# Units of 512 tokens with the leftovers as one more unit, and the first pair loaded in three pieces

**Trace summary.** How to read it: one execution, slowest core, us unless ns; L and a number is a source line. 1 busy time by engine, 2 the same in 40 slices (tenths; PEclk the granted TensorE clock), 3 DMA queues, 4 the chain that set the end, 5 groups by cost and what they waited for, 6 DMA issues and landing times.

```text
span 997.6 us, 24821 instructions
## 1 busy us (share of the span) xinstructions
PE 913.8 (92%) x9384; PEld 643.3 (64%) x9384; DVE 844.8 (85%) x1462; ACT 863.5 (87%) x2709; POOL 614.1 (62%) x477
## 2 busy tenths in 40 slices
PE   0647888999999999999999999999999999999985
PEld 0226655767776777777677777677777776677762
DVE  6698999999999999999999999999989887754442
ACT  0745987899999999899999999899999999899981
POOL 0443546666676767576666667567666766666762
PEclk9976999999999999999999999999999999999997
DMA  9751022132323223232322323132010111111111
GB/s 272 194 147 48 1 81 88 57 104 65 112 79 91 84 84 101 68 112 79 91 84 84 103 66 112 57 113 84 30 57 29 57 49 37 57 36 50 57 57 55
DMA packets 49079, 80.65 MB, mean 81 GB/s; under 512 B 5568, under 2 KB 48704, under 8 KB 48832
## 3 DMA queue, kind: packets, MB, share of 16 engines
q1 hardware_dynamic: 48960, 79.06, 25.9%
HBM read 40.51 MB, written 38.54 MB: 79 GB/s over the span
## 4 chain that ended last, share of the span: by engine, by line
PE 74%; DVE 10%; ACT 6%; POOL 5%; issue 1%; SPq 1%; DMA 1%; POOLq 0%; ACTq 0%
PE tm L425 21%; PE tm L420 9%; PE tp L437 8%; PE hl L357 6%; PE tm L414 5%; PE hl L320 4%; PE tp L444 3%; PE hl L362 3%; PE hl L380 3%; PE hl L375 3%; POOL ge_lo L638 2%; PE hl L325 2%; PE hl L342 2%; ACT z L515 2%; DVE bn L730 2%; DVE z L874 2%
## 5 line engine op out<-in xcount | busy, mean ns | idle before, releaser
L630 POOL TENSOR_TENSOR rs<-ssq,neg_half 112x4 f32<-112x4 f32 x224 | 248.4, 1109 | 240.5 <-ACT z L515 239.6
L638 POOL TENSOR_TENSOR ge_lo<-ge,ge_hi 128x448 f16<-128x448 f32 x224 | 326.2, 1465 | 68.2 <-ACT ge_hi L545 68.0
L515 ACT ACTIVATE z<-tm 112x194 f32<-112x194 f32 x896 | 284.8, 337 | 52.2 <-PE tm L425 52.1
L874 DVE TENSOR_TENSOR z<-tm,rs 112x768 f32<-112x768 f32 x224 | 212.9, 951 | 63.6 <-POOL rs L630 63.4
L515 ACT ACTIVATION_READ_ACCUMULATOR z<-tm 112x1 f32 x896 | 191.6, 214 | 0.0
L527 ACT ACTIVATE ge<-tp,par 128x448 f32<-128x448 f32 x224 | 163.3, 729 | 17.1 <-PE tp L437 16.4
L545 ACT ACTIVATE ge_hi<-ge 128x448 f16<-128x448 f32 x224 | 174.4, 779 | 3.6
L437 PE MATMUL tp<-cst,z 112*128 112x112 f32 x896 | 130.3, 268 | 7.6 <-ACT ge L527 4.1
L437 PEld LDWEIGHTS tp<-cst,z 112*128 112x128 f32 x896 | 91.3, 142 | 49.2 <-issue 37.2
L506 ACT ACTIVATE x_hi<-X,gscale 128x448 f16<-128x448 f32 x168 | 106.4, 674 | 14.7 <-DVE gscale L831 14.7
L425 PE MATMUL tm<-w_hi,x_hi 128*112 128x192 f16 x448 | 116.2, 259 | 0.0
(11 more groups left out here) (134 smaller groups left out, 2144.9 us busy)
## 6 DMA issues: line engine op xcount, KB each, us to landing
X<-x SPq DMA_DIRECT2D x56, 448.0 KB, 3.6
out<-X SPq DMA_DIRECT2D x56, 448.0 KB, 2.7
X<-x SPq DMA_DIRECT2D x112, 112.0 KB, 3.7
out<-X SPq DMA_DIRECT2D x112, 112.0 KB, 2.8
X<-weights SPq DMA_DIRECT2D x1, 1024.0 KB, 11.5
cst<-consts SPq DMA_DIRECT2D x1, 704.0 KB, 9.6
X<-biases SPq DMA_DIRECT2D x1, 192.0 KB, 2.7
par<-params SPq DMA_DIRECT2D x1, 6.5 KB, 1.7
```

The costliest lines, as they stand in the source:

```text
L515: last = nc.scalar.activation(z[n][:, 2 * h + k, i * TW:(i + 1) * TW], tm[h][:, i, k * TW:(k + 1) * TW], ACT.Square, scale=float(C) ** -0. ...
L630: nc.gpsimd.tensor_tensor(rs[n][:, 2 * h:2 * h + 2, :], ssq[n][:, 2 * h:2 * h + 2, :], neg_half[0:TT, 0:4].rearrange("p (i k) -> p i k", i=2),
L638: nc.gpsimd.tensor_tensor(ge_lo[n][:, g % 2, PART[h], :], ge[n][:, PART[h], :], ge_hi[n][:, g % 2, PART[h], :], ALU.subtract).then_inc(s_g ...
L874: nc.vector.tensor_tensor(z[n][:, 2 * h:2 * h + 2, 0:2 * C].rearrange("p k (i o) -> p i k o", i=2), tm[h][:, :, 0:2 * TW].rearrange("p i ( ...
```

**Starting point.**

- time, median of 3: 997.18 us (997.07 to 998.17)
- profiled execution: 999.41 us, span 997.6 us
- PE (TensorE) busy: 913.8 us, 92%
- PEld (weight loads) busy: 643.3 us, 64%
- DVE (VectorE) busy: 844.8 us, 85%
- ACT (ScalarE) busy: 863.5 us, 87%
- POOL (GpSimd) busy: 614.1 us, 62%
- chain that ended last: PE 74%, DVE 10%, ACT 6%, POOL 5%
- mean granted TensorE clock: 0.978

**Computes.**

```python
v = groupnorm(x, groups=32)                # over 6 channels x 3136 positions, eps 1e-5
x = x + hadamard256(pad(v))[:192]          # a mix of channels at every position
h = groupnorm(x, groups=32)                # again, on the new x
h = W1 @ h + b1                            # 192 -> 192 at every position (token)
h = gelu(layernorm(h, g1, beta1))          # over the 192 channels, exact gelu
h = gelu(layernorm(W2 @ h + b2, g2, beta2))
x = x + W3 @ h + b3
```

**Patch.** A pair is cut into 6 units of 512 tokens, and the 64 tokens left over of each pair are gathered into one more unit of 8 x 64 tokens, which takes step 44 of now 49. The leftovers take their Hadamard product and their statistics with the last unit of their pair (`h_left`, `residual_left`), are stored to the output tensor (`save_left`), loaded back from it into the staging area (`load_left`) and split there with the scale of their own pair (`split_left`). The selector of the bias rows becomes one per pair, so that tokens of eight pairs can meet their own bias in one unit. The first pair is loaded in three pieces of one, two and three units, where it was loaded unit by unit. The constants come in two transfers. The shift of the first group norm is multiplied in fp16 halves with the fp16 Hadamard matrix. The order of work in the step of each engine is changed in places.

```diff
-U = 7
+U = 6
 N = U * PAIRS
-UT = HW // U
+UT = 512
+REM = HW - U * UT
 K = 4
...
 H_AHEAD = U + 1
-STATS_AHEAD = 2 * U + 3
-FIRST_H = {1: (7, -1), 2: (8, 9), 3: (10, -1), 4: (11, 12), 5: (13, -1)}
-FIRST_XS = {0: (-1, 7), 1: (8, 9), 2: (-1, 10), 3: (11, 12), 4: (-1, 13)}
-FIRST_STATS = {0: (42, 42), 1: (42, 54), 2: (54, 54), 3: (54, 63)}
+STATS_AHEAD = 2 * U + 2
+FIRST_H = {1: (6, -1), 2: (7, 8), 3: (9, -1), 4: (10, 11)}
+FIRST_XS = {0: (-1, 6), 1: (7, 8), 2: (-1, 9), 3: (10, 11)}
+FIRST_STATS = {0: (36, 36), 1: (36, 46), 2: (46, 46), 3: (46, 54)}
+NL = N + 1
+DPOS = 44
+LEFT_SPLIT = {DPOS - 3: (0, 1, 2), DPOS - 2: (3, 4, 5), DPOS - 1: (6, 7)}
+def unit_at(g):
+    if not 0 <= g < NL or g == DPOS:
+        return -1
+    return g - (g > DPOS)
+PIECES = ((0, 1), (1, 3), (3, 6))
+def piece_end(a):
+    return next(end - 1 for first, end in PIECES if a < end) if a < U else a
+def loads(p, u):
+    return 48 * (p + (piece_end(u) == u))
...
+        xs_hi = sb("xs_hi", [128, 3, 2 * UT + REM], F16)
...
+        ones = sb("ones", [128, PAIRS * TT], F16)
...
+            def load(a, end=None):
+                p = a // U
+                t0, u, at = a % U * UT, ((end or a + 1) - 1) % U, (p % NX) * SLOT
+                t1 = u * UT + wide(u)
+                sp.dma_start(X[:, at:at + 2 * BLK].rearrange("c (i t) -> c i t", i=2)[:, :, t0:t1],
+                             x[2 * p:2 * p + 2, 0:CA, t0:t1].rearrange("i c t -> c i t")).then_inc(s_load[u], 16)
                 for i in range(2):
-                    sp.dma_start(X[i * CC:(i + 1) * CC, at + 2 * BLK + t0:at + 2 * BLK + t0 + UT],
-                                 x[2 * p + i, CA:C, t0:t0 + UT]).then_inc(s_load[u], 16)
+                    sp.dma_start(X[i * CC:(i + 1) * CC, at + 2 * BLK + t0:at + 2 * BLK + t1],
+                                 x[2 * p + i, CA:C, t0:t1]).then_inc(s_load[u], 16)
+            def put(p, t0, t1, done):
+                at = (p % NX) * SLOT
+                sp.dma_start(out[2 * p:2 * p + 2, 0:CA, t0:t1].rearrange("i c t -> c i t"),
+                             X[:, at:at + 2 * BLK].rearrange("c (i t) -> c i t", i=2)[:, :, t0:t1]).then_inc(done, 16)
+                for i in range(2):
+                    sp.dma_start(out[2 * p + i, CA:C, t0:t1],
+                                 X[i * CC:(i + 1) * CC, at + 2 * BLK + t0:at + 2 * BLK + t1]).then_inc(done, 16)
             def store(g):
-                p, u = divmod(g, U)
-                t0, at = u * UT, (p % NX) * SLOT
                 sp.wait_ge(s_fin, 2 * (g + 1))
-                sp.dma_start(out[2 * p:2 * p + 2, 0:CA, t0:t0 + UT].rearrange("i c t -> c i t"),
-                             X[:, at:at + 2 * BLK].rearrange("c (i t) -> c i t", i=2)[:, :, t0:t0 + UT]
-                             ).then_inc(s_store, 16)
+                if g == DPOS:
+                    for i in range(2):
+                        lower = slice(i * CC, (i + 1) * CC)
+                        sp.dma_start(out[i:B:2, 0:CA, U * UT:HW].rearrange("p c t -> c p t"),
+                                     left[:, i, :].rearrange("c (p t) -> c p t", p=PAIRS)).then_inc(s_store, 16)
+                        sp.dma_start(out[i:B:2, CA:C, U * UT:HW].rearrange("p c t -> c p t"),
+                                     left[lower, 2, :].rearrange("c (p t) -> c p t", p=PAIRS)).then_inc(s_store, 16)
+                    return
...
+            def save_left(q):
+                sp.wait_ge(s_res_left, q + 1)
+                put(q, U * UT, HW, s_saved)
+            def load_left(first, end):
+                sp.wait_ge(s_saved, 48 * end)
                 for i in range(2):
-                    sp.dma_start(out[2 * p + i, CA:C, t0:t0 + UT],
-                                 X[i * CC:(i + 1) * CC, at + 2 * BLK + t0:at + 2 * BLK + t0 + UT]).then_inc(s_store, 16)
+                    lower = slice(i * CC, (i + 1) * CC)
+                    cols = slice(first * REM, end * REM)
+                    images = slice(2 * first + i, 2 * end, 2)
+                    sp.dma_start(left[:, i, cols].rearrange("c (p t) -> c p t", p=end - first),
+                                 out[images, 0:CA, U * UT:HW].rearrange("p c t -> c p t")).then_inc(s_left, 16)
+                    sp.dma_start(left[lower, 2, cols].rearrange("c (p t) -> c p t", p=end - first),
+                                 out[images, CA:C, U * UT:HW].rearrange("p c t -> c p t")).then_inc(s_left, 16)
             sp.dma_start(par[:, :], params).then_inc(s_small, 16)
             sp.dma_start(bst.rearrange("p n o -> p (n o)"), biases).then_inc(s_small, 16)
-            for g in range(U):
-                load(g)
-            sp.dma_start(cst[:, :], consts).then_inc(s_cload, 16)
+            for first, end in PIECES:
+                load(first, end)
+            sp.dma_start(cst[:, :], consts[:, 0:640]).then_inc(s_cload, 16)
+            sp.dma_start(stage[:, 7552:7552 + 640], consts[:, 640:1280]).then_inc(s_cload, 16)
             sp.dma_start(stage[:, 0:2048], weights).then_inc(s_wload, 16)
-            for g in range(U, 2 * U):
-                sp.wait_ge(s_load[g - U], 48)
-                load(g)
+            for a in range(U, 2 * U):
+                sp.wait_ge(s_load[piece_end(a - U)], 48)
+                load(a)
+            save_left(0)
             sp.wait_ge(s_wlo, 3)
-            for g in range(2 * U, 3 * U):
-                sp.wait_ge(s_load[g - 2 * U], 96)
-                load(g)
-            for g in range(N):
+            for a in range(2 * U, 3 * U):
+                sp.wait_ge(s_load[a - 2 * U], loads(1, a - 2 * U))
+                load(a)
+            for g in range(NL):
+                if g % U == U - 3 and g // U + 1 < PAIRS:
+                    save_left(g // U + 1)
                 store(g)
-                if g + NX * U < N:
+                a = unit_at(g)
+                if 0 <= a < N - NX * U:
+                    sp.wait_ge(s_store, 48 * (a + 1))
+                    sp.wait_ge(s_load[a % U], loads(a // U + NX - 1, a % U))
+                    load(a + NX * U)
+                if g == DPOS - 7:
                     sp.wait_ge(s_store, 48 * (g + 1))
-                    sp.wait_ge(s_load[g % U], 48 * (g // U + NX))
-                    load(g + NX * U)
-            sp.wait_ge(s_store, 48 * N)
+                    load_left(0, PAIRS - 1)
+                if g == DPOS - 5:
+                    load_left(PAIRS - 1, PAIRS)
+            sp.wait_ge(s_store, 48 * N + 64)
...
+            def h_left(a):
+                if not 0 <= a < N or a % U < U - 1:
+                    return
+                free("a", "b")
+                parts = [xs_at(v, a, UT + REM)[:, :, UT:UT + REM] for v in (xs_hi, xs_lo)]
+                for i in range(2):
+                    for r, part in enumerate(parts):
+                        nc.tensor.matmul(hl[:, i, 0:REM], h16[:, AA, :], part[:, i, :], start=(r == 0), stop=False,
+                                         skip_group_check=True)
+                for r, part in enumerate(parts):
+                    nc.tensor.matmul(hl[:, 0, REM:2 * REM], h16[:, CCB, :], part[:, 2, :], start=False, stop=False,
+                                     skip_group_check=True)
+                for r, part in enumerate(parts):
+                    for i in range(2):
+                        rows = slice(64 * i, 64 * i + 64)
+                        nc.tensor.matmul(hl[:, i, 0:REM], h16[rows, CA_, :], part[rows, 2, :], start=False,
+                                         stop=(r == 1), skip_group_check=True)
+                for r, part in enumerate(parts):
+                    for i in range(2):
+                        cols = slice(64 * i, 64 * i + 64)
+                        last = nc.tensor.matmul(hl[cols, 0, REM:2 * REM], h16[:, AC_, cols], part[:, i, :], start=False,
+                                                stop=(r == 1), skip_group_check=True)
+                last.then_inc(s_h_left, 1)
+                held["a"] = held["b"] = s_res_left, a // U + 1
...
+                    if n == 0 and g == DPOS:
+                        for k in range(2):
+                            at = 2 * (2 * h + k) * TT + REM
+                            nc.tensor.matmul(dst[:, i, k * TW:(k + 1) * TW], ones[rows, at:at + TT], bias_rows[0][rows, k, :],
+                                             start=(k == 0), stop=False, skip_group_check=True)
+                    else:
+                        of = a // U * TT if n == 0 else 0
+                        nc.tensor.matmul(dst[:, i, 0:2 * TW], ones[rows, of:of + TT],
+                                         bias_rows[n][rows, :, :], start=True, stop=False, skip_group_check=True)
...
                 h_c(h_unit(g, 0))
+                h_left(h_unit(g, 0))
                 gn_means(gn2_pair(g), 1)
+                gn_means(gn1_pair(g), 0)
                 group(g - 1, 1, 0)
-                gn_means(gn1_pair(g), 0)
                 transposes(g, 0, 0)
                 l3_ab(g - 2)
```

(120 more changed lines are left out.)

230 lines of the change are left out of this document (125 added, 105 removed).

**After the run.** The edit saved 4.2% of the run time.

The kernel after takes 955.52 us (953.29 to 958.38, 4 runs) against 997.67 us (997.07 to 999.67, 4 runs) before: ratio 0.9576, 95% interval 0.9546 to 0.9605, 42 us less. The profiled execution has a span of 953.6 us, where that of before had 997.6.

A forecast was written before the change was run, and what follows sets the result against it. The prediction took TensorE to bound the kernel in the steady stretch. Its terms: 997 - 54 (groups) - 5 (transposes) + 8 (leftovers' Hadamard products) + 3.5 (start) + 2 (drain) = 951.5, near 951 us, range 938 to 965.

The forecast's parts named there:

- The main cause: Whole kernel: 56 steps become 49, while a layer group costs the same with 128 tokens held as with 112.
- Seven steps fewer save 54 us of groups on TensorE: TensorE's layer groups: four a step at 1.92 us each, 28 groups removed, 54 us, all on the bound engine.
- The strongest way to slower: Group products on TensorE: 128-column loads no longer hide, spacing 0.094 becomes 0.15 us, 2.7 us a step, kernel near 1080 us.
- Transposes 5 us less, Hadamard products of the leftovers 8 us more: TensorE: fewer transposes, of 128 columns, save 5 us; eight added sets of 64-column Hadamard products cost 1 us each.
- Two terms that the forecast had at nothing: TensorE: Hadamard and last layer stream tokens, so their total stays; the first group norm's shift got no term.
- TensorE stays the bound, small waits return some us: Steady stretch: TensorE bounds at 499.67 of 500 us; VectorE gets tighter, and small waits may return some us.
- VectorE's average: VectorE in a step after: 14.8 us times 8/7, less per-step work, an estimated 16.5 of 17 us.
- 3.5 us at the start for the large last piece: Start: nine statistics blocks of about 0.6 us wait for the last piece, where three took 1.69 us; 3.5 us more.
- 2 us more for the drain: End of the kernel: longer units lengthen the drain by about 2 us.

**Why the prediction was right in its time, and where it was wrong in its reasons.**

It forecast 951 us, range 938 to 965, and 955.5 was measured, 42 us less than the 997.7 us of before.

**The main cause held.** The kernel is faster because the tokens take 49 steps instead of 56, and much of a step costs the same for 512 tokens as for 448. On TensorE, which bound the plain steps before, a layer group costs 1.77 us with 128 tokens held in the array and 1.83 with 112, and there are 28 groups fewer; the groups are 60 of the 73.6 us by which its busy time fell. A regular pair fell from 111.3 to 102.4 us. Five of them give 44.6 us; start and end together took 0.6 back of it, which leaves the 44.0 us between the two profiled spans. The new order of the calls is a small part: put alone into the kernel before, it gave 992.0 us against 999.2 for the kernel before, run beside it, a ratio of 0.992 (0.9905 to 0.9935).

**Seven steps fewer save 54 us of groups on TensorE: under-sized.** By the pair's rate 224 x 1.83 less 196 x 1.77 is 63 us; the whole execution gives 60.3. The 28 groups fewer are 51 us of it, at 1.83 us each where the forecast had 1.92; the rest is that a group itself got 0.06 us shorter. The likely reason is the weight load: one of 128 fp16 columns took 98 ns and one of 112 had taken 130, and the 0.06 us lie in two places where a load can be less hidden, before a group's first product (0.17 us instead of 0.20) and before the second of those on all 128 partitions (0.09 instead of 0.12). No run varied the load alone. The strongest way to slower in the prediction, that loads of 128 columns would stick out behind 192 moving ones and space the products 0.15 us apart, did not come: they start 0.083 us apart in both kernels (the forecast read 0.094 off the chain), and the longer loads were those of before. The Trainium skill, "TensorE: Matmul & The Clock Gate", section "Weight-path perf modes — Fast Weight Load (FWL) and DoubleRow", says that the fast load is on when the number of weights is 128 and the type is not FP32. The trace agrees: the fp16 load got shorter at 128 columns, and the fp32 loads of the transposes took 141 ns in both kernels.

**Transposes 5 us less, Hadamard products of the leftovers 8 us more.** The transposes fell by 4.1 us in all, from 150.2 to 146.1, but not because there are fewer: the new order of calls alone, in the kernel before, had them at 143.9. The leftovers' products took 0.6 us a pair, 5.1 us in all, less than was forecast. Two terms that the forecast had at nothing fell as well: the shift of the first group norm, now multiplied in fp16 halves, from 8.7 to 1.9 us, and layer 3 from 185.9 to 178.5, where the order alone gave 179.8. In the page TensorE's busy time fell by 73.6 us, where the forecast's terms came to 51.

**TensorE stays the bound, small waits return some us: the step that failed.** The forecast took TensorE, busy for 499.67 of 500 us, as the one bound before and after. Already before that held in part: with 28 us of TensorE work taken out of the kernel before, 0.5 us a step, it became 17 us faster. After, 29.6 us of the 73.6 came back as idle TensorE, 11.4 of them in the five regular pairs, 8.8 in the start and 9.4 in the rest. In the regular pairs it idles 2.4 us a pair. With 0.5 us of TensorE work a step taken out of the kernel after, its pairs still took 102.4 us and the whole 951.6 instead of 955.5; the same cut in the kernel before had shortened its plain steps by 0.4 us and the whole to 982.1 us against 999.2. ScalarE was already at 14.9 of the 15.3 us of a plain step, and is now at 16.0 of 16.1. VectorE works 18.0 of 18.4 us in a step with group norm work: with half of the second statistics left out, a pair fell to 100.6 us and the kernel to 946.4 us. The limits lie close: with ScalarE relieved by 0.7 us (eight squares of 256 ns instead of 339) the plain step fell by 0.2 only, from 16.07 to 15.85 us, where TensorE is full. With the statistics halved it fell to the same 15.85, so that ScalarE alone is not shown to bind it. What binds the steps of 15.5 and 17.2 us is open: less work on TensorE or ScalarE left them as they were, and less on VectorE took 0.1 and 0.2 us off them. The forecast had VectorE's average right, 16.5 us a step (16.3 measured), but the average over six steps hid that in three of the six VectorE is busier than TensorE, and in the plain ones ScalarE as busy.

**3.5 us at the start for the large last piece: the mechanism was right, and the size of the piece's own cost nearly so.** The first group reduction starts at 27.9 us instead of 25.7. With the first pair loaded unit by unit and all else as in the kernel after it starts at 25.3, and the kernel takes 953.4 us; the three pieces cost about 2 us. The start lost more than that: five units were finished at 202.9 us before, four at 204.1 after, so the step that was saved there gained nothing. Two causes are in sight, VectorE and TensorE's clock. The start of the kernel before, and then after (busy us of PE, PEld, DVE, ACT, POOL, then the granted clock, DMA share and GB/s):

```profile
110.00:120.00 10.00, 8.22 (x88) 5.97 (x86) 8.98 (x15) 8.68 (x29) 7.09 (x5) 1.00 0.00 0
130.00:150.00 20.00, 18.71 (x200) 13.46 (x199) 20.00 (x33) 17.62 (x56) 9.15 (x8) 1.00 0.22 70
```

```profile
110.00:120.00 10.00, 9.16 (x75) 6.77 (x74) 5.86 (x9) 9.51 (x27) 6.17 (x5) 0.69 0.01 2
130.00:150.00 20.00, 14.47 (x116) 8.46 (x114) 19.56 (x40) 11.28 (x29) 8.68 (x7) 0.84 0.25 80
150.00:160.00 10.00, 9.69 (x75) 6.76 (x74) 7.46 (x16) 8.17 (x25) 4.22 (x4) 0.81 0.00 0
```

VectorE is nearly full from 130 to 150 us in both, but after, TensorE is idle for 5.5 us there, mostly behind VectorE's additions of Hadamard products. Yet with half of the second statistics left out, the four units were still finished at 204.0 us, so that VectorE is not shown to set the start. The clock was at its lower level for some 17 us between 100 and 160 us (by mean clocks of 0.97, 0.69, 0.84 and 0.81 in the stretches from 100, 110, 130 and 150 us), where before it was full from 110 us to 960; and from 144.9 to 155.7 us the chain runs over TensorE. One of the four executions with the statistics halved had a mean clock of 0.981 and took 936.4 us, the three others had 0.968 to 0.970 and took 944.9 to 948.1. No run separates the two causes, and how much each costs is open.

**2 us more for the drain: the place was right, the mechanism was not.** The last steps are a loop through all engines, with TensorE idle for a part of it: 15.16 us each with TensorE busy for 43.97 of 50 us, where before they took 14.17 with 46.92 of 50. A last step fell by 0.5 us with 0.5 us less TensorE work in it and by 0.3 with ScalarE's squares shortened. The loop also holds GpSimd's two subtractions, which grew with the unit, from 2.85 to 3.22 us; no run shortened them. With the old order of two calls restored in the last steps they took 14.85 us and the kernel 955.4 us, so the order is the smaller part. From 715.7 us to the end, 15 steps took as long as 16 had.

That the forecast came within 5 us is therefore luck in good part, two errors that nearly cancel: TensorE's work fell by 23 us more than was counted (73.6 against 51), and 24 us more than was counted were lost to other engines and to waits (29.6 against 5.5).

**What to carry to other kernels.**

When fewer and larger units take fixed work off the fullest engine, the step falls only as far as the other engines let it: compute the sum for the larger unit for every engine, and for each kind of step, not as an average over a pair. In the plain steps here TensorE, ScalarE and VectorE were all above 90% busy, and with one of them relieved the next limit stood 0.2 to 0.4 us away. Fp16 weights of fewer than 128 columns are worth a look, since those of 112 loaded slower here than those of 128.

**What was not expected of the hardware.**

- An fp16 weight load of 112 columns took 130 ns and one of 128 columns 98 ns, in the same place of the same stream. The products behind them started 0.083 us apart with either.
- An engine that the profile shows 100% busy need not bind: in the kernel before, a step of 18.1 us with TensorE busy for all of it (18.10 of 18.10 us) kept its length when 0.5 us of TensorE work was taken out (TensorE was then busy for 17.70 us of it).
- TensorE's clock was granted at its lower level (1.2 of 2.4 GHz) for part of two more stretches at the start of the kernel after, at 110 to 120 us (mean 0.69) and 130 to 160 us (0.84 and 0.81). Before the first TensorE had been busy for 6.63 of 10 us, before the second it had waited for VectorE; a row of twelve products of a group took 2.04 us there instead of 1.10. In the kernel before the clock was at its full level from 110 to 960 us.
